# A low-rank product on TensorE: its second pass on half the contraction rows, both column halves side by side, with one operand transposed twice

## The chip, the core and the metric

One Trainium2 chip; the kernel runs on one of its NeuronCores. The metric is the device time of one execution in microseconds (us), a median over runs. TensorE's clock has two levels, 1.2 and 2.4 GHz; the profile gives the share that was granted.

## What is computed

The reference builds 48 tiles of 128 tokens by 1024 features (16 of them rows of an embedding table, 32 from a state-space kernel), and sends each through an attention block and a feed-forward block. Only the feed-forward block is touched here:

```python
gate_probs = softmax(xf @ gate_W.T)                 # 8 experts
weights, sel = top_k(gate_probs, 2)                 # normalised over the two
h = einsum('td,erd->ter', xf, A)                    # 8 experts x rank 8 = 64 numbers a token
h = h * (w_dense[:, :, None] * SCALING)
out = xf @ W_base.T + einsum('ter,eor->to', h, B)   # B seen as a 64 x 1024 matrix
```

The last product is the low-rank one: 128 tokens x 64 numbers, times 64 x 1024.

## The kernel before

Every float32 product is made from float16 halves. A value is split in a high half (its rounding to float16) and a low half (the rest), and three of the four partial products are added up in PSUM: high by high, high by low, low by high. `PASSES` in the PE program is that list. Each engine has its own program, and semaphores order them; the order of work is written out by hand. One step handles one tile `j` of 128 tokens, in a software pipeline: while tile `j` goes through attention and feed-forward, the projections q, k, v of tile `j + 1` are made.

The PE program of a step (`step`, line 1070) issues, in this order: the attention scores (`scores`, `attend`: 32 pairs of small matmuls, lines 1008 and 1009), in the later steps `tokgen` (line 986, which makes new tokens), three projection units (`project`, `unit`: 24 matmuls of 128 x 512 each, line 1000), the second `attend`, two more units, the transposes of the normalised rows (line 994), the sixth unit, the transposes of the tile after next, the gate product (line 1111: the gate and A together, 72 columns), and then the base product of the feed-forward block: `unit` for column half 0 into `pj[0]`, and for half 1 into `pj[1]`. Before the last three matmuls of half 1 the low-rank part comes in:

- VectorE (line 778 is the last of its small operations) has left the scaled hidden values in `hs2`, 128 tokens x (64 high halves, 64 low halves), and PE transposes all of it in one matmul with the identity (line 1127), into 128 partitions: rows 0 to 63 the high halves, rows 64 to 127 the low ones.
- ScalarE copies the result from PSUM to `hsT` (`copy_hidden`, line 924) and signals `hst_sb`.
- PE meanwhile does the last three base matmuls, waits for `hst_sb` and multiplies four times (line 1132), 128 x 512 each: for each column half once with `lb_split[:, 0]` (high halves of B) and once with `lb_split[:, 1]` (low halves). `lb_split` holds the 64 rows of B twice, in partitions 0 to 63 and 64 to 127, so one matmul over 128 rows adds the products of both halves of the hidden values: all four partial products are made.
- After each half PE signals `ffn`, and VectorE (`ffn_evac`, line 655) adds `pj[0]`, then `pj[1]`, to the tile.

`scores` of the next step waits for `hst_sb` among others, and the first projection of the step writes `pj[0]`, so it waits for `fev`, VectorE's signal after it has read it. `tokgen` is the one place where matmuls of 64 output columns stand: two of them, one for output partitions 0 to 63 and one for 64 to 127, alternate (line 986). Every other matmul of the steady steps has 128 rows and 128 stationary columns.

Of the kernel before, what the change touches and what calls it, by code (L numbers as in the profile page):

```python
# [16 lines left out]
F16 = mybir.dt.float16  # L17
# [3 lines left out]
ALU = mybir.AluOpType  # L21
ACT = mybir.ActivationFunctionType
AX = mybir.AxisListType

P = 128
# [6 lines left out]
HALF = 512  # L32
NE, RANK = 8, 8
NL = NE * RANK
# [33 lines left out]
def build_kernel(nc, craw, phase, abslog, consts, ids, table, wq, wk, wv, wb, bias, gate_a, lora_b, out):  # L68
    with ExitStack() as ctx:
        def sb(name, shape, dt):  # L70
            return ctx.enter_context(nc.sbuf_tensor(name, shape, dt))

        def sem(name):
            return ctx.enter_context(nc.semaphore(name))
# [3 lines left out]
        lb_split = sb("lb_split", [P, 2, D], F16)  # L78
# [4 lines left out]
        ident16 = sb("ident16", [P, P], F16)  # L83
# [21 lines left out]
        midx = sb("midx", [P, 8], U32)  # L105
        hsf = sb("hsf", [P, NL], F32)
        ssq = hsf[:, 0:4 * NQ].rearrange("p (n k) -> p n k", n=4)
        peak, spot = hsf[:, 16:17], hsf[:, 24:32]
        angles = sb("angles", [P, 4, NROW], F32)
        ph_w, ph_h, ph_l, al_in = (angles[:, i, :] for i in range(4))  # L110
        hs2 = sb("hs2", [P, 2, NL], F16)
        hsT = sb("hsT", [P, P], F16)
# [61 lines left out]
        pj = [ctx.enter_context(nc.psum_tensor(f"pj{i}", [P, HALF], F32)) for i in range(2)]  # L174
        ps_t = ctx.enter_context(nc.psum_tensor("ps_t", [P, D], F32))
        ps_a = ctx.enter_context(nc.psum_tensor("ps_a", [P, 2 * D], F32))
        ps_norm = (ps_a[:, D:2 * D], ps_t[:, :])
        ps_g = ps_a[:, 0:NE + NL]
        ps_g2 = ps_t[:, 0:NE + NL]
        ps_hs2 = ps_t[:, HALF:HALF + NL].bitcast(F16)  # L180
        pair = ps_a[:, :].rearrange("p (t s g) -> p t s g", s=2, g=32)
        ps_hs = ps_a[:, HALF:HALF + NL].bitcast(F16)


        names = """ids_in ph_in al_in bias_in gate_in lora_in const_in wq0_in wq1_in wk0_in wk1_in wv0_in wv1_in wb0_in wb1_in
# [8 lines left out]
        S = {n: sem("s_" + n) for n in names}  # L194
# [229 lines left out]
        def _(dve):  # L424
            v = nc.vector
# [252 lines left out]
            def step(j, s, ready, count, more=True):  # L678
# [70 lines left out]
                def mchain(ins):  # L749
                    cnt[0] += 1  # L750
                    ins.then_inc(S["moe_d"], 1)
                    dve.wait_ge(S["moe_d"], base + cnt[0])
# [4 lines left out]
                if early:  # L757
# [15 lines left out]
                mchain(v.tensor_tensor(hsf[:, :].rearrange("p (e r) -> p e r", e=NE),  # L773
                                       hidden.rearrange("p (e r) -> p e r", e=NE),
                                       w0[:, :, None].broadcast_to([P, NE, RANK]), ALU.mult))
                mchain(v.tensor_copy(hs2[:, 0, :], hsf[:, :]))
                assert cnt[0] == 14
                v.tensor_tensor(hs2[:, 1, :], hsf[:, :], hs2[:, 0, :], ALU.subtract).then_inc(S["hs_d"], 1)
                if more and not early:
                    low_v(j + 1)  # L780

# [23 lines left out]
        def _(act):  # L805
            a = nc.scalar
# [114 lines left out]

            def copy_hidden(j, src):
                act.wait_ge(S["hst_ps"], j + 1)
                a.activation(hsT[:, :], src, ACT.Copy).then_inc(S["hst_sb"], 1)  # L924

            def step(j, s, make, tok, more=True):
                last = isinstance(j, int) and j == NTILE - 1
# [9 lines left out]
                if last:  # L937
                    copy_hidden(j - 1, ps_hs2)
# [38 lines left out]
        def _(pe):  # L977
            t = nc.tensor
            PASSES = ((0, 0), (0, 1), (1, 0))

            def tokgen(q):

                pe.wait_ge(S["sv_done"], q + 1)
                for i4 in range(NI):
                    for r in range(2):
                        ins = t.matmul(ps_t[64 * r:64 * r + 64, 256 * i4:256 * i4 + 256],  # L986
                                       s_mat[:, (r * NI + i4) * NCH:(r * NI + i4 + 1) * NCH],
                                       v_mat[:, 256 * r:256 * r + 256], start=True, stop=True)
                ins.then_inc(S["tokgen_ps"], 1)
# [7 lines left out]
            def unit(dst, xT, w, half, stop, chunks=range(KC)):  # L997
                for k in chunks:
                    for a, (x, y) in enumerate(PASSES):
                        ins = t.matmul(dst, xT[:, x, k, :], w[:, k, y, HALF * half:HALF * (half + 1)],  # L1000
                                       start=(k == 0 and a == 0), stop=(stop and k == KC - 1 and a == 2))
                return ins
# [11 lines left out]
            def project(n, u, before=None, chunks=range(KC)):  # L1014

                if u == 0:
                    pe.wait_ge(S["x1_lo"], n + 1)
                if u < 2:
                    if before is not None:
                        pe.wait_ge(S["fev"], before + u)  # L1020
                else:
                    pe.wait_ge(S["evac"], 6 * n + u - 1)
                ins = unit(pj[u % 2][:, :], x1T, wsplit["qkv"[u // 2]], u % 2, True, chunks)
                if chunks[-1] == KC - 1:
                    ins.then_inc(S["proj"], 1)
# [8 lines left out]
            def spread_norm(n):  # L1034
                pe.wait_ge(S["sumsq"], NQ * (n + 1))
                spread(n + 1, ssq[:, n, :], NQ)
# [8 lines left out]
            for w in range(3):  # L1045
                if w > 0:
                    pe.wait_ge(S["evac"], 2 * w)
                for k in range(KC):
                    pe.wait_ge(S["wlo"], KC * w + k + 1)
                    for half in range(2):  # L1050
                        ins = unit(pj[half][:, :], x1T, wsplit["qkv"[w]], half, True, range(k, k + 1))
# [7 lines left out]
            def scores(j, ahead):  # L1059

                pe.wait_ge(S["dq_hi"], G * (j + 1))
                pe.wait_ge(S["dq_lo"], G * (j + 1))
                pe.wait_ge(S["k_lo"], j + 1)
                if not (isinstance(j, int) and j == 0):
                    pe.wait_ge(S["hs_d"], j - ahead)
                    pe.wait_ge(S["hst_sb"], j - ahead)
                    pe.wait_ge(S["c_both"], 2 * j)
                attend(kT2, "scores")

            def step(j, make, tok, more=True):  # L1070
                first = isinstance(j, int) and j == 0

                last = isinstance(j, int) and j == NTILE - 1
                early = isinstance(j, int) and j == NTILE - 2
                if not last:
                    scores(j, 0)
                if more:
                    pe.wait_ge(S["x1_lo"], j + 2)
                if first:
                    spread_norm(3)  # L1080
                if tok:
                    tokgen(j - (NTEXT - 2))
                if more:
                    for u in range(3):
                        project(j + 1, u, None if first else 2 * j - 1)

                pe.wait_ge(S["dv_hi"], G * (j + 1))
                pe.wait_ge(S["dv_lo"], G * (j + 1))
                pe.wait_ge(S["p_lo"], j + 1)
                pe.wait_ge(S["s_both"], 2 * j + 2)  # L1090
                attend(pT2, "ctx_ps")
                if more:
                    project(j + 1, 3)
                    project(j + 1, 4)
                if tok:
                    pe.wait_ge(S["h_tok"], j - (NTEXT - 3))
                transposes(j, "xn2", "x2t_ps")
                if more:
                    project(j + 1, 5)
                pe.wait_ge(S["x2_lo"], j + 1)  # L1100
                if make:
                    transposes(j + 2, "xn1", "x1t_ps")

                if early:
                    scores(j + 1, 1)
                else:
                    pe.wait_ge(S["c_both"], 2 * j + 2)
                gate, turned = (ps_g2, ps_hs2) if early else (ps_g, ps_hs)
                for k in range(KC):
                    for a, (x, y) in enumerate(PASSES):  # L1110
                        ins = t.matmul(gate, x2T[:, x, k, :], ga_split[:, y, k, :],  # L1111
                                       start=(k == 0 and a == 0), stop=(k == KC - 1 and a == 2))
                ins.then_inc(S["gate_ps"], 1)
                if more:
                    pe.wait_ge(S["evac"], 6 * j + 11)
                else:
                    pe.wait_ge(S["fev"], 2 * j - 1)
                if first:
                    pe.wait_ge(S["wlo"], 4 * KC)
                unit(pj[0][:, :], x2T, wsplit["b"], 0, False)  # L1120
                if more:
                    pe.wait_ge(S["evac"], 6 * j + 12)
                else:
                    pe.wait_ge(S["fev"], 2 * j)
                unit(pj[1][:, :], x2T, wsplit["b"], 1, False, range(KC - 1))
                pe.wait_ge(S["hs_d"], j + 1)
                t.transpose(turned, hs2[:, :, :].rearrange("p s e -> p (s e)"), ident16[:, :]).then_inc(S["hst_ps"], 1)  # L1127
                unit(pj[1][:, :], x2T, wsplit["b"], 1, False, range(KC - 1, KC))
                pe.wait_ge(S["hst_sb"], j + 1)
                for half in range(2):  # L1130
                    for y in range(2):
                        ins = t.matmul(pj[half][:, :], hsT[:, :], lb_split[:, y, HALF * half:HALF * (half + 1)],  # L1132
                                       start=False, stop=(y == 1))
                    ins.then_inc(S["ffn"], 1)

            step(0, True, False)
# [57 lines left out]
```

## Time and profile before

| | before |
|---|---|
| median of 3 runs | 2528.7 us (2528.62 to 2529.46) |
| profiled execution | 2529.38 us |
| its span, first to last instruction | 2527.6 us |
| what lies around the span | 1.8 us |
| granted TensorE clock, mean over the span | 0.986 |
| PE busy | 2421.4 us, 96% |
| VectorE busy | 1901.5 us, 75% |
| ScalarE busy | 1431.9 us, 57% |
| steps | 48 |

The profile is of one execution. PE counts a matmul from its start to the modelled end of its results, so successive matmuls overlap in the record: the distance of two starts tells what one costs a full PE, the duration tells when a reader can begin. PEld is the load of the stationary operand, which can run beside the matmul before it. A chain of waits follows the end of the program back, at each step to what released it.

### The profile page before, as it was taken

Reading aid. Unit: us, or ns where it says so; the run is one execution under the profiler, and the core shown is the slowest. Engines: PE = TensorE matmul, PEld = TensorE weight load, DVE = VectorE, ACT = ScalarE, POOL = GpSimd, SP = SyncE. Lnnn points to the kernel's source line nnn. Section 1 sums busy time; section 2 is a strip of 40 time slices with the busy share of each in tenths; the row PEclk is TensorE's granted clock in tenths of the full one; section 3 lists DMA queues with packets and bytes.
Section 4 is the critical chain, followed back from the end, with each engine's and each line's share of the span. In section 5 each row is a group of like instructions: output and inputs, shape, how many; then the busy total and the mean of one; then the engine's idle time right before and its main releaser. Section 6 shows DMA issues by size and latency. Waiting matters only on the chain.

```text
span 2527.6 us, 44646 instructions
## 1 busy us (share of the span) xinstructions
PE 2421.4 (96%) x18052; PEld 1256.8 (50%) x18052; DVE 1901.5 (75%) x2724; ACT 1431.9 (57%) x1584; POOL 637.3 (25%) x700
## 2 busy tenths in 40 slices
PE   3689999999999999999999999999999999999996
PEld 1245555555555555555555555555555555555553
DVE  6677777777777777777777777777778777877775
ACT  4756666665654555555545554655465546554653
POOL 1014544441102321132113211322132212221200
PEclk9799999999999999999999999999999999999998
DMA  7000000000000000000000000000000000000000
GB/s 307 1 17 22 21 34 30 21 21 32 23 20 29 12 15 12 20 12 15 12 20 12 15 12 20 12 15 12 18 13 15 12 14 17 15 12 12 16 9 18
DMA packets 21781, 60.71 MB, mean 24 GB/s; under 512 B 2928, under 2 KB 11248, under 8 KB 20720
## 3 DMA queue, kind: packets, MB, share of 16 engines
q1 hardware_dynamic: 19440, 51.89, 5.4%
q0 software_dynamic: 2304, 8.39, 1.0%
q8 instruction: 15, 0.25, 0.0%
q14 instruction: 22, 0.18, 0.0%
HBM read 32.75 MB, written 27.53 MB: 24 GB/s over the span
## 4 chain that ended last, share of the span: by engine, by line
PE 72%; DVE 14%; issue 9%; ACT 3%; POOL 2%; DMA 1%; DVEq 0%; POOLq 0%; ACTq 0%
PE pj L1000 58%; PE ps_a L1008 4%; PE ps_t L994 3%; PE ps_t L986 2%; DVE area L514 2%; DVE stat L494 2%; PE ps_a L1009 2%; PE pj L1132 1%; PE ps_a L1111 1%; DVE area L712 1%; POOL area L401 1%; DVE area L595 1%; DVE area L519 1%; DVE area L715 1%; DVE area L691 1%
## 5 line engine op out<-in xcount | busy, mean ns | idle before, releaser
L1000 PE MATMUL pj<-area 128*128 128x512 f16 x9216 | 2037.6, 381 | 24.7 <-DVE area L595 17.0
L1000 PEld LDWEIGHTS pj<-area 128*128 128x128 f16 x9216 | 892.6, 98 | 1084.4 <-issue 47.3
L401 POOL TENSOR_TENSOR area<-area,smax 128x1024 f32<-128x1024 f32 x48 | 91.8, 1912 | 1282.4 <-DVE smax L676 1282.4
L860 ACT ACTIVATE area<-d_hi 32x1024 f16<-32x1024 f16 x384 | 403.2, 1050 | 7.2
L860 ACT ACTIVATE area<-area 32x1024 f16<-32x1024 f16 x380 | 400.6, 1054 | 9.3
L514 DVE STREAM_TRANSPOSE area<-pj 128x512 f32<-128x512 f32 x288 | 307.8, 1070 | 23.7 <-PE pj L1000 15.7
L519 DVE SCALAR_TENSOR_TENSOR area<-area,biasT 128x1024 f32<-128x1024 f32 x144 | 205.7, 1428 | 5.2
L845 ACT ACTIVATE area<-ps_a 128x512 f32<-128x512 f32 x192 | 114.4, 597 | 162.8 <-PE ps_a L1009 162.8
L655 DVE SCALAR_TENSOR_TENSOR area<-pj,fac,area 128x512 f32<-128x512 f32 x96 | 67.7, 746 | 175.8 <-PE pj L1132 175.7
L924 ACT ACTIVATE hsT<-ps_a 128x128 f16<-128x128 f16 x47 | 13.0, 277 | 317.5 <-PE ps_a L1127 317.5
L1008 PEld LDWEIGHTS ps_a<-area 128*128 128x128 f16 x3072 | 177.7, 96 | 15.4 <-issue 7.8
L1008 PE MATMUL ps_a<-area 128*128 128x64 f16 x3072 | 182.8, 190 | 1.4 <-issue 1.4
L1009 PE MATMUL ps_a<-area 128*128 128x32 f16 x3072 | 181.6, 178 | 0.0
L1009 PEld LDWEIGHTS ps_a<-area 128*128 128x128 f16 x3072 | 173.7, 96 | 9.4
L838 ACT ACTIVATE area<-ps_t 128x1024 f16<-128x1024 f32 x96 | 98.2, 1023 | 129.7 <-PE ps_t L994 128.6
L376 POOL TENSOR_SCALAR rs<-mv 128x1 f32<-128x1 f32 x96 | 52.0, 542 | 472.1 <-DVE mv L498 472.0
L947 ACT ACTIVATE area<-area 128x1024 f16<-128x1024 f32 x47 | 49.7, 1057 | 203.5 <-DVE area L519 203.5
L994 PE MATMUL ps_t<-const_sb,area 128*128 128x128 f32 x768 | 103.8, 279 | 28.5 <-DVE area L502 17.7
L494 DVE BATCH_NORM_STATS2 stat<-area 128x6 f32<-128x512 f32 x192 | 123.0, 682 | 6.7 <-DMA area<-in_table,idx_all 5.0
L693 DVE TENSOR_TENSOR area<-area 128x1024 f16<-128x1024 f32 x48 | 84.3, 1757 | 53.9 <-ACT area L936 53.9
L502 DVE TENSOR_SCALAR area<-area,mv,rs 128x1024 f32<-128x1024 f32 x96 | 80.4, 838 | 56.5 <-POOL rs L379 56.5
L507 DVE TENSOR_TENSOR area<-ps_t,area 128x1024 f16<-128x1024 f32 x96 | 116.9, 1218 | 4.3 <-ACT area L838 3.8
(177 smaller groups left out, 2202.3 us busy)
## 6 DMA issues: line engine op xcount, KB each, us to landing
out_rows<-area SPq DMA_DIRECT2D x48, 512.0 KB, 2.6
area<-in_wq SPq DMA_DIRECT2D x2, 2048.0 KB, 13.4
area<-in_wk SPq DMA_DIRECT2D x2, 2048.0 KB, 24.5
area<-in_wv SPq DMA_DIRECT2D x2, 2048.0 KB, 33.3
area<-in_wb SPq DMA_DIRECT2D x2, 2048.0 KB, 41.6
area<-in_craw SPq DMA_DIRECT2D x32, 128.0 KB, 2.1
power_tables<-area SPq DMA_DIRECT2D x8, 288.0 KB, 2.1
area<-power_tables SPq DMA_DIRECT2D x32, 72.0 KB, 1.9
```

Source lines behind the costliest of these rows:

```text
L401: g.tensor_tensor(out=p3, in0=p3, in1=srec[:, :, None].broadcast_to([P, 32, 32]), op=ALU.mult) .then_inc(S["pnorm"], 1)
L494: ins = v.bn_stats(stat[:, w, 6 * k:6 * k + 6], h_buf[slot][:, HALF * k:HALF * (k + 1)])
L507: v.tensor_tensor(xT[:, 1, :, :].rearrange("p k t -> p (k t)"), ps_t[:, :], xT[:, 0, :, :].rearrange("p k t -> p (k t)"), ALU.subtract).th ...
L514: v.transpose(dst, pj[u % 2][:, :].rearrange("p (b t) -> p b t", t=32)).then_inc(S["evac"], 1)
L519: v.scalar_tensor_tensor(t3, t3, QKV_DOWN, biasT[:, w, :][:, None, :].broadcast_to([P, 32, 32]), ALU.mult, ALU.add).then_inc(S["biased"], 1)
L838: a.activation(xT[:, 0, :, :].rearrange("p k t -> p (k t)"), ps_t[:, :], ACT.Copy).then_inc(S[done], 1)
L845: a.activation(dst.rearrange("p (t g) -> p t g", g=32)[:, tt, :], pair[:, tt, 1, :], ACT.Copy)\
L860: a.activation(diag[q, part, :, q], src[q, :].rearrange("p (t b) -> p t b", b=32), ACT.Copy)\
L994: ins = t.transpose(ps_t[:, P * k:P * (k + 1)], xn[:, P * k:P * (k + 1)], ident)
L1000: ins = t.matmul(dst, xT[:, x, k, :], w[:, k, y, HALF * half:HALF * (half + 1)], start=(k == 0 and a == 0), stop=(stop and k == KC - 1 and ...
L1008: t.matmul(ps_a[:, 64 * tt:64 * tt + 64], diag[:, 0, tt, :], moving[:, :, cols], start=True, stop=False)
L1009: ins = t.matmul(ps_a[:, 64 * tt + 32:64 * tt + 64], diag[:, 1, tt, :], moving[:, 0, cols], start=False, stop=True)
```

## The change

The two halves in `hs2` change places: the low halves come first, the high halves second. The transpose then gives low halves in rows 0 to 63 and high halves in rows 64 to 127. A second transpose, of the high halves alone, gives them in rows 0 to 63 of the next 128 columns; ScalarE copies it with an instruction of its own into `hsT_hi`, which lies over `hsf`. The first pass stays (both column halves over 128 rows, high halves of B). The second pass has only the high halves of the hidden values by the low halves of B: column half 0 from rows 0 to 63, column half 1 from rows 64 to 127. The product of the two low halves is no longer made. The signal for column half 0 now comes after the third matmul.

```diff
+        hsT_hi = hsf[:, :].bitcast(F16)
...
-        ps_hs2 = ps_t[:, HALF:HALF + NL].bitcast(F16)
+        ps_hs2 = ps_t[:, HALF:HALF + 2 * NL].bitcast(F16)
...
-        ps_hs = ps_a[:, HALF:HALF + NL].bitcast(F16)
+        ps_hs = ps_a[:, HALF:HALF + 2 * NL].bitcast(F16)
...
-                mchain(v.tensor_copy(hs2[:, 0, :], hsf[:, :]))
+                mchain(v.tensor_copy(hs2[:, 1, :], hsf[:, :]))
                 assert cnt[0] == 14
-                v.tensor_tensor(hs2[:, 1, :], hsf[:, :], hs2[:, 0, :], ALU.subtract).then_inc(S["hs_d"], 1)
+                v.tensor_tensor(hs2[:, 0, :], hsf[:, :], hs2[:, 1, :], ALU.subtract).then_inc(S["hs_d"], 1)
...
             def copy_hidden(j, src):
                 act.wait_ge(S["hst_ps"], j + 1)
-                a.activation(hsT[:, :], src, ACT.Copy).then_inc(S["hst_sb"], 1)
+                a.activation(hsT[:, :], src[:, 0:P], ACT.Copy)
+                a.activation(hsT_hi[0:NL, :], src[0:NL, P:2 * P], ACT.Copy).then_inc(S["hst_sb"], 1)
...
                 pe.wait_ge(S["hs_d"], j + 1)
-                t.transpose(turned, hs2[:, :, :].rearrange("p s e -> p (s e)"), ident16[:, :]).then_inc(S["hst_ps"], 1)
+                t.transpose(turned[:, 0:P], hs2[:, :, :].rearrange("p s e -> p (s e)"), ident16[:, :])
+                ins = t.transpose(turned[0:NL, P:2 * P], hs2[:, 1, :], ident16[:, :])
+                ins.then_inc(S["hst_ps"], 1)
                 unit(pj[1][:, :], x2T, wsplit["b"], 1, False, range(KC - 1, KC))
                 pe.wait_ge(S["hst_sb"], j + 1)
                 for half in range(2):
-                    for y in range(2):
-                        ins = t.matmul(pj[half][:, :], hsT[:, :], lb_split[:, y, HALF * half:HALF * (half + 1)],
-                                       start=False, stop=(y == 1))
+                    t.matmul(pj[half][:, :], hsT[:, :], lb_split[:, 0, HALF * half:HALF * (half + 1)],
+                             start=False, stop=False)
+                for half, (left, rows) in enumerate(((hsT_hi, slice(0, NL)), (hsT, slice(NL, P)))):
+                    ins = t.matmul(pj[half][:, :], left[rows, :], lb_split[rows, 1, HALF * half:HALF * (half + 1)],
+                                   start=False, stop=True)
                     ins.then_inc(S["ffn"], 1)
```

How the instructions stand, first on PE at the end of a step of the loop (`hs` is `hs2`, and where the stationary operand is `hsT_hi` the row names `hsf`, over which it lies). Before:

```order
L1000 MATMUL pj<-area 128x512 x20
L1127 MATMUL ps_a<-ident,hs 128x128 [waits s_hs_d]
L1000 MATMUL pj<-area 128x512 x3
L1132 MATMUL pj<-lb_split,hsT 128x512 [waits s_hst_sb]
L1132 MATMUL pj<-lb_split,hsT 128x512 x3
```

And with the change, where the same code stands two to six lines further down:

```order
L1002 MATMUL pj<-area 128x512 x20
L1129 MATMUL ps_a<-ident,hs 128x128 [waits s_hs_d]
L1130 MATMUL ps_a<-ident,hs 64x128
L1002 MATMUL pj<-area 128x512 x3
L1135 MATMUL pj<-lb_split,hsT 128x512 [waits s_hst_sb]
L1135 MATMUL pj<-lb_split,hsT 128x512
L1138 MATMUL pj<-lb_split,hsf 128x512
L1138 MATMUL pj<-lb_split,hsT 128x512
```

The second transpose stands between the first and the three base matmuls, and two of the four low-rank matmuls are those over 64 rows. ScalarE, the second place, at the same point of a step (`moe` is the gate's exponential ahead of it, `ps_a` the PSUM that holds the transposes and then the scores). Before:

```order
L959 ACTIVATE moe<-moe 128x8
L924 ACTIVATE hsT<-ps_a 128x128
L845 ACTIVATE area<-ps_a 128x512 x2
```

And with the change:

```order
L961 ACTIVATE moe<-moe 128x8
L925 ACTIVATE hsT<-ps_a 128x128
L926 ACTIVATE hsf<-ps_a 64x128
L846 ACTIVATE area<-ps_a 128x512 x2
```

One copy is added behind the first, and `hst_sb`, which the first low-rank matmul waits for, comes from the second.

## Rows read from the trace of the kernel before

**Rows 1.** The page: busy time by engine, and the chain that ended last
```profile
PE 2421.4 (96%) x18052; PEld 1256.8 (50%) x18052; DVE 1901.5 (75%) x2724; ACT 1431.9 (57%) x1584; POOL 637.3 (25%) x700
PE 72%; DVE 14%; issue 9%; ACT 3%; POOL 2%; DMA 1%; DVEq 0%; POOLq 0%; ACTq 0%
```
**Rows 2.** Chain of waits through a late step: start us, us, what
```profile
1412.79 9.71 PE pj L1000 x45
1423.21 0.86 PE pj L1132 x4
```
**Rows 3.** Busy time by engine in one late step: us, then PE, PEld, DVE, ACT, POOL
```profile
1422.34:1473.00 50.66, 50.57 (x382) 26.39 (x381) 38.76 (x54) 28.13 (x31) 12.60 (x11) 1.00 0.04 14
```
**Rows 4.** Chain of waits through the end of an early step: start us, us, what
```profile
223.20 0.86 PE pj L1132 x4
...
225.84 0.60 ACT area L845
...
226.47 0.70 DVE area L663
```
**Rows 5.** Timeline, end of a late step: start us, us, engine, line, what [idle before]
```profile
1422.34 0.22 PE L1127 MATMUL ps_a<-ident,hs 128*128 128x128 f16 x1
...
1422.40 0.81 PE L1000 MATMUL pj<-area 128*128 128x512 f16 x3
1422.60 0.28 ACT L924 ACTIVATE hsT<-ps_a 128x128 f16<-128x128 f16 x1 [7.43 <-PE ps_a L1127]
1422.92 0.65 PEld L1132 LDWEIGHTS pj<-lb_split,hsT 128*128 128x128 f16 x4 [0.21 <-ACT hsT L924]
1423.04 1.03 PE L1132 MATMUL pj<-lb_split,hsT 128*128 128x512 f16 x4
1423.68 0.75 DVE L655 SCALAR_TENSOR_TENSOR area<-pj,fac,area 128x512 f32<-128x512 f32 x1 [3.67 <-PE pj L1132]
```
**Rows 6.** Groups of PE matmuls by shape, whole program
```profile
L1000 PE MATMUL pj<-area 128*128 128x512 f16 x9216 | 2037.6, 381 | 24.7 <-DVE area L595 17.0 <-DVE area L514 7.7
L986 PE MATMUL ps_t<-area 128*64 128x256 f32 x512 | 62.3, 385 | 0.0
```
**Rows 7.** Timeline of PE into and out of line 986, narrow windows
```profile
1425.61 0.19 PE L1008 MATMUL ps_a<-area 128*128 128x64 f16 x1
1425.64 0.18 PE L1009 MATMUL ps_a<-area 128*128 128x32 f16 x1
1425.75 0.65 PE L986 MATMUL ps_t<-area 128*64 128x256 f32 x4
...
1427.09 0.39 PE L986 MATMUL ps_t<-area 128*64 128x256 f32 x2
...
1427.31 0.39 PE L986 MATMUL ps_t<-area 128*64 128x256 f32 x2
1427.63 0.39 PE L1000 MATMUL pj<-area 128*128 128x512 f16 x1
```
**Rows 8.** Loads of the stationary operand by shape: line 1000 and line 986
```profile
L1000 PEld LDWEIGHTS pj<-area 128*128 128x128 f16 x9216 | 892.6, 98 | 1084.4 <-issue 47.3 <-DVE area L514 8.2 <-DVE area L595 0.3
L986 PEld LDWEIGHTS ps_t<-area 128*64 128x64 f32 x512 | 33.9, 136 | 15.0
```
**Rows 9.** Line 924 over the program, and two ScalarE copies in a row
```profile
L924 ACT ACTIVATE hsT<-ps_a x47: 277/277/278, 173.3 to 2522.0; 128x128 f16<-128x128 f16 x47
...
1399.26 2.14 ACT L860 ACTIVATE area<-area 32x1024 f16<-32x1024 f16 x2
L860 ACT ACTIVATE area<-area 32x1024 f16<-32x1024 f16 x380 | 400.6, 1054 | 9.3
```
**Rows 10.** Timeline of step 46, where the copy comes late
```profile
2491.21 0.13 PEld L1132 LDWEIGHTS pj<-lb_split,hsT 128*128 128x128 f16 x2 [1.86 <-ACT hsT L924]
2491.21 1.04 PE L1132 MATMUL pj<-lb_split,hsT 128*128 128x512 f16 x2 [0.96 <-ACT hsT L924]
```
**Rows 11.** Timeline of the last step's end
```profile
2523.07 1.41 DVE L655 SCALAR_TENSOR_TENSOR area<-pj,fac,area 128x512 f32<-128x512 f32 x2 [7.10 <-PE pj L1132]
```

## The prediction

> **What bounds the kernel now.** I read the page first: PE is busy 96% of the span and is 72% of the chain that ended last [rows 1]. The mean hides stages, so I looked at one late step by itself: of 50.66 us PE is busy 50.57 [rows 3], and its chain of waits is PE from end to end: 45 base matmuls in 9.71 us, then the four low-rank ones in 0.86 [rows 2]. What is put on PE's path there, or taken from it, counts in full. In the early steps the chain leaves PE after the four low-rank matmuls and goes on, behind the first scores, through ScalarE and VectorE (line 845, line 663) [rows 4]. The changed place, the end of the step ahead of the scores, lies on the chain in both kinds of step, so I count 48 steps alike. All this is at a granted clock of 1.00, the upper level [rows 3].
>
> Next, the timeline of the changed place [rows 5]. I count from the start of the transpose, 1422.34. The next matmul starts 0.06 later, which is what the transpose costs PE. Its result ends after 0.22; ScalarE starts 0.04 after that, at +0.26, and copies for 0.28; 0.04 to 0.05 later, at +0.58, the load for the first low-rank matmul begins, and that matmul starts at +0.70. This is exactly three slots of 0.216 after +0.06 (four low-rank matmuls take 0.86, so a slot is 0.216): PE loses nothing now. But the load's group shows 0.21 of waiting for line 924, and a load must come ahead of its matmul: the copy has only about 0.1 us to spare (+0.58 against +0.70).
>
> **What the change costs, step by step.** Edits with one answer first: in `hs2` the halves change places, with the same two VectorE instructions, 0. The wider views of PSUM, 0. Column half 0 is signalled after the third matmul, where it was the second; VectorE (line 655) has idled for 3.67 us when its signal comes, 0.64 after the first low-rank matmul starts [rows 5]. What could become late is line 663 of the early steps, its next work on the chain, at 226.47, over 3 us behind that matmul [rows 4]. With the signal at +0.96 behind it (below) and 1.41 for both halves [rows 11] VectorE is free at +2.37. Covered with 0.9 to spare, 0; without the cover it would cost 0.32 a step.
>
> *Second transpose.* By itself it costs PE one more slot like the first, 0.06. But it has 64 output columns, and the only such matmuls here are line 986. Going into them, a row of line 1009 starts 0.03 after its forerunner, yet the first of line 986 starts 0.11 after the last of line 1009; going out, the last pair starts at 1427.31, one slot is 0.22 (1427.09 to 1427.31), and line 1000 starts at 1427.63, 0.32 later [rows 7]. So each border costs 0.08 to 0.10, though between matmuls of equal shape the sum of slots leaves nothing. The Trainium skill, TensorEngine Tiling (Array Packing), section Tiling Modes, has as a rule that a change of tiling mode, not of the tile, drains the engine; this speaks against the change, and the trace agrees (0.10 a border). By that page's speedup table alone, without the rule, the second pass would gain up to a slot a step, which is rival 2. I take 0.10 a border. The second transpose then starts at +0.06 + 0.10 = +0.16 and ends at +0.38.
>
> *Second copy.* ScalarE starts 0.04 later, at +0.42. Two copies in a row take 2.14 against 1.05 each [rows 9], so they do not overlap and leave 0.02 to 0.03 between them. The new one has as many elements per partition as the first, 0.28 [rows 9]. The end is +0.42 + 0.28 + 0.02 + 0.28 = +1.00, the load begins 0.05 later, and where a load comes late its matmul starts with it (2491.21 both) [rows 10]: +1.04 to +1.05, for +0.70 before. PE itself would be ready at +0.16 + 0.06 + 0.10 + 3 x 0.216 = +0.97, so the copy ends last. I take **+0.34** a step. Bounds: with no borders at the transpose everything comes 0.10 earlier and the sum is +0.24; with a load of the 64 columns as slow as that of line 986, 0.136 against 0.098 [rows 8], it is at most +0.39.
>
> *Second pass.* Before: four slots, 0.86. The pair of line 986 shows what two halves of the array do: two records together last 0.39, one alone 0.385, and pair follows pair in one slot of 0.22 [rows 6, 7], so two matmuls run in the time of one. They are column halves and float32; for row halves the trace has nothing nearer, and the two new ones write to different buffers (`pj[0]`, `pj[1]`). After: two slots, a border 0.10, one slot for the pair plus 0.01, a border 0.10 into the scores: 0.43 + 0.10 + 0.23 + 0.10 = 0.86. The slot saved is paid back by the two borders: **0.00**. Bounds: no borders, -0.21; borders and no overlap, +0.21. I take the value in between since the rows show both the overlap and the borders, at the same instructions.
>
> *Ends.* In the last step VectorE's two evacuations (0.75 and then the rest of 1.41) close the program [rows 11]. They wait for the first `ffn`: before 0.64 after the first low-rank matmul [rows 5], now two slots, a border and 0.38 + 0.04 later, 0.95 to 0.96: +0.32 once. In step 46 the transpose is early and the copy late, so only the second copy adds, 0.30 for 0.34.
>
> **Sum.** 48 x (0.34 + 0.00) + 0.32 = 16.6 us on the profiled execution's 2529.4 (span 2527.6 and 1.8 around it), or 2546.0. That execution is 0.7 above the median of the runs, 2528.7, so the median should be 2545.3; I give 2545, 0.65% slower. About 0.2%, 5 us, is what a measurement of this kernel can tell from no change.
>
> **Rivals.**
> 1. *The second transpose changes no mode*, since its outputs start at partition 0 as an ordinary matmul's. +0.24 a step: 48 x 0.24 + 0.32 = 12, 2541. For it: nothing here shows a 64-column float16 matmul. Against: line 986's lower member starts at partition 0 too, and runs beside its partner. Chance 0.12.
> 2. *The two row halves need no border.* Then the second pass is three slots, -0.21 a step: 48 x 0.13 + 0.1 = 6, 2535, chance 0.09; if the transpose has no border either, 48 x 0.03 = 1.5, 2530, not slower, chance 0.05. The table in that page of the Trainium skill, which gives two row tiles up to twice the rate, would alone make it this one. Against: 0.10 at both borders of line 986.
> 3. *The pair does not run side by side*, so the change does not do what it says, and PE pays four slots and the borders: +0.55 a step, 48 x 0.55 + 0.5 = 27, 2555. For it: two row halves feed the same output partitions, which line 986's pair does not. Chance 0.10.
> 4. *Faster.* The place is the wait of the first low-rank matmul for `hst_sb`, at line 1134 of the changed code. If the two ScalarE copies overlapped almost wholly, as both are small and mostly fixed time (0.28 for 128 elements against 1.05 for 1024), and no border existed, PE would pay 0.06 for the transpose and save 0.21: -0.15 a step, 48 x 0.15 = 7, 2521.5. It decides from the point where the second copy ends less than 0.2 after the first would have. Against: 0.02 to 0.03 between copies in rows 9, never an overlap. Chance 0.04.
>
> **The numbers.** The forecast has 0.60, the rivals 0.12, 0.14 (0.09 and 0.05), 0.10 and 0.04. The range reaches down over rivals 1 and the first of 2, to 2534, and up to 2552, for borders or loads of 0.05 more each (0.15 a step is 7 us); rival 3, rival 4 and the second of rival 2 are left out, 0.19. Faster by over 0.2%: 0.04, rival 4. Within: 0.05, the second of rival 2. Slower: 0.91.
>
> **What the new profile would show.** From the start of the first transpose to that of the first low-rank matmul of a late step 1.04 (0.70 before), with two ScalarE copies of 0.28 behind each other, and the load waiting for the second. The second transpose 0.16 after the first, and the base matmul 0.16 behind it. The two matmuls over 64 rows 0.01 apart, 0.31 to 0.32 behind the one ahead, and the scores 0.32 behind them. The step 51.0 long, for 50.66. It would be wrong if the second transpose followed at 0.06 (rival 1), if the pair came 0.22 after the matmul ahead (rival 2), if its members were 0.22 apart (rival 3), or if the scores' end or a wait on VectorE took up the shift in the early steps, which would leave these at 49.4 and take up to 12 x 0.34 = 4 us off.

## The result, and the profile after

| | before | after |
|---|---|---|
| median of 5 runs each | 2528.62 us | 2542.19 us |
| ratio, 95% interval | | 1.0053 (1.004 to 1.0066) |
| profiled execution, span | 2529.38, 2527.6 | 2542.81, 2541.0 |
| granted clock, mean | 0.986 | 0.986 |

The changed kernel is 13.6 us slower by the medians, 13.4 by the profiled executions. The prediction was 2545 with a range of 2534 to 2552. The windows view over a late step of the changed kernel (from one first transpose to the next: length, then PE, PEld, DVE, ACT and POOL busy, the granted clock, DMA):

```profile
1428.81:1479.76 50.95, 50.87 (x384) 26.25 (x382) 38.72 (x54) 28.30 (x32) 12.61 (x11) 1.00 0.04 14
```

A step is 50.95 long, for 50.66 [rows 3]: +0.29. The spans differ by 13.4, which is 0.28 for each of the 48 steps. PE is as full as before, the clock the same; VectorE and POOL do what they did. The chain of waits of the changed kernel through the end of a late step:

```profile
1419.26 9.71 PE pj L1002 x45
1428.97 0.06 PE ps_a L1129
1429.03 0.17 PE ps_a L1130
1429.20 0.75 PE pj L1002 x3
1429.96 0.43 PE pj L1135 x2
1430.39 0.32 PE pj L1138
```

Before, the same place of the chain, between the two lines of [rows 2], was:

```profile
1422.50 0.06 PE ps_a L1127
1422.56 0.65 PE pj L1000 x3
```

The chain is PE alone; ScalarE's copies are not on it. What is new in it is 0.17 for the second transpose and 0.10 in the three base matmuls (0.75 for 0.65). The low-rank matmuls, 0.86 before, are 0.43 + 0.32 = 0.75 up to the end of the pair's slot, behind which one more border follows (a border is the time lost where the shape of the matmuls changes). The timeline of the same place, to be held against [rows 5]:

```profile
1428.81 0.22 PE L1129 MATMUL ps_a<-ident,hs 128*128 128x128 f16 x1
1428.96 0.11 PEld L1130 LDWEIGHTS ps_a<-ident,hs 128*64 128x64 f16 x1 [0.26 <-issue]
1428.96 0.24 PE L1130 MATMUL ps_a<-ident,hs 128*64 128x128 f16 x1
...
1429.14 0.82 PE L1002 MATMUL pj<-area 128*128 128x512 f16 x3
1429.24 0.28 ACT L925 ACTIVATE hsT<-ps_a 128x128 f16<-128x128 f16 x1 [7.60 <-PE ps_a L1130]
1429.41 0.26 ACT L926 ACTIVATE hsf<-ps_a 64x128 f16<-64x128 f16 x1
1429.72 0.17 PEld L1135 LDWEIGHTS pj<-lb_split,hsT 128*128 128x128 f16 x2 [0.26 <-ACT hsf L926]
1429.79 0.59 PE L1135 MATMUL pj<-lb_split,hsT 128*128 128x512 f16 x2
...
1430.32 0.39 PE L1138 MATMUL pj<-lb_split,hsf 64*128 64x512 f16 x1
1430.33 0.39 PE L1138 MATMUL pj<-lb_split,hsT 64*128 64x512 f16 x1
...
1430.64 0.20 PE L1010 MATMUL ps_a<-area 128*128 128x64 f16 x1
```

The second transpose starts 0.15 after the first, and the base matmul 0.18 after it. Its load begins in the same hundredth as the matmul (1428.96 both), while the load of the transpose before the change began 0.21 ahead: at this change of shape no load runs ahead. Whether the 0.10 of a border is the array emptying or the load that starts late, no run here separates. ScalarE's second copy starts 0.17 after the first, while that one still runs for 0.11 by the record. The first low-rank matmul starts at 1429.79, 0.98 after the first transpose, written +0.98 (before +0.70). The pair's members start 0.01 apart, 0.31 behind the second low-rank matmul (1429.79 + 0.22 = 1430.01), and the scores 0.32 behind them. From the first low-rank matmul to the scores it is 0.85, before 0.86.

The early steps pay the same. Timelines of the first transpose in the second and the thirteenth step, before:

```profile
222.33 0.22 PE L1127 MATMUL ps_a<-ident,hs 128*128 128x128 f16 x1
763.83 0.22 PE L1127 MATMUL ps_a<-ident,hs 128*128 128x128 f16 x1
```

And with the change:

```profile
221.94 0.22 PE L1129 MATMUL ps_a<-ident,hs 128*128 128x128 f16 x1
766.67 0.22 PE L1129 MATMUL ps_a<-ident,hs 128*128 128x128 f16 x1
```

The shift goes from -0.39 to +2.84, so 3.23 over 11 early steps, 0.29 a step.

### The profile page after: what moved, and what is told of

It is laid out like the page before. It is cut to its first block, busy times and chain, and to the rows that moved or that the text cites. A ratio compares the mean times of both kernels' runs of the same rounds, so it can differ in the third digit from the quotient of the medians.

```text
span 2541.0 us, 44790 instructions
## 1 busy us (share of the span) xinstructions
PE 2434.6 (96%) x18100; PEld 1250.4 (49%) x18100; DVE 1901.2 (75%) x2724; ACT 1439.5 (57%) x1632; POOL 638.2 (25%) x700
## 4 chain that ended last, share of the span: by engine, by line
PE 72%; DVE 14%; issue 9%; ACT 3%; POOL 2%; DMA 1%; DVEq 0%; POOLq 0%; ACTq 0%
PE pj L1002 58%; PE ps_a L1010 4%; PE ps_t L996 3%; PE ps_t L988 2%; DVE area L515 2%; DVE stat L495 2%; PE ps_a L1011 2%; PE ps_a L1113 1%; DVE area L713 1%; POOL area L402 1%; DVE area L596 1%; DVE area L520 1%; DVE area L716 1%; DVE area L692 1%; PE pj L1135 1%
## 5 line engine op out<-in xcount | busy, mean ns | idle before, releaser
L839 ACT ACTIVATE area<-ps_t 128x1024 f16<-128x1024 f32 x96 | 98.3, 1024 | 128.7 <-PE ps_t L996 127.5
```

The lines of the kernel that those rows point to most:

```text
L839: a.activation(xT[:, 0, :, :].rearrange("p k t -> p (k t)"), ps_t[:, :], ACT.Copy).then_inc(S[done], 1)
```

## The experiments

The theory after reading the trace: **the slot that the pair saves is paid back by its own two borders, and the loss is the second transpose with two more borders; the second copy costs nothing here, since it overlaps the first and PE is ready later than it.** Rivals: the loss lies in the pair's borders; or in the copies; or in the second transpose whatever its shape. The first four ran on one chip, with 2528.91 for the kernel before; their times are medians.

**wide_turn.** The same change, with a transpose that changes no shape.

```diff
-        hs2 = sb("hs2", [P, 2, NL], F16)
+        hs2 = sb("hs2", [P, 3, NL], F16)
...
+            v.memset(hs2[:, 2, :], 0.0)
...
-                ins = t.transpose(turned[0:NL, P:2 * P], hs2[:, 1, :], ident16[:, :])
+                ins = t.transpose(turned[:, P:2 * P], hs2[:, 1:3, :].rearrange("p s e -> p (s e)"), ident16[:, :])
```

(To make room for it, seven small tiles became columns of one.)

> The changed kernel, but the second transpose is 128 columns wide (a third slot of zeros behind the high halves, so that its 128 outputs are high halves and zeros); the copy and the pair stay. Theory (the second transpose costs its slot of 0.056 and two borders of 0.10 because it has 64 output columns, and the second ScalarE copy starts 0.17 after the first): start to start 0.056 for 0.149 and 0.056 for 0.176 around it, then the second copy ends last and the first low-rank matmul starts 0.80 after the first transpose (0.98 in the changed kernel, 0.70 before). That is 0.18 x 48 = 8.7 us less than the changed kernel: 2533.5. Rival (the second transpose costs this for being a further PSUM write with its own load, whatever its width): 2542.

Measured: 2534.24, ratio 1.0021 (1.0011 to 1.003), +5.3 on the kernel before, and 8.3 less than the changed kernel has over its own. The timeline:

```profile
1422.75 0.22 PE L1131 MATMUL ps_a<-ident,hs 128*128 128x128 f16 x1
1422.81 0.22 PE L1132 MATMUL ps_a<-ident,hs 128*128 128x128 f16 x1
1422.87 0.81 PE L1004 MATMUL pj<-area 128*128 128x512 f16 x3
...
1423.55 0.60 PE L1137 MATMUL pj<-lb_split,hsT 128*128 128x512 f16 x2
```

The second transpose now costs a slot, 0.06, and the first low-rank matmul starts at +0.80. It has more outputs and takes less time, so the cost was in the 64-column shape and not in the work. The rival that a second transpose costs this whatever its width is out. Here the copies do end last (PE would be ready at 1422.87 + 0.65 = 1423.52).

**wide_turn_four_slots.** As wide_turn, the second pass again over 128 rows.

```diff
-                for half, (left, rows) in enumerate(((hsT_hi, slice(0, NL)), (hsT, slice(NL, P)))):
-                    ins = t.matmul(pj[half][:, :], left[rows, :], lb_split[rows, 1, HALF * half:HALF * (half + 1)],
+                for half in range(2):
+                    ins = t.matmul(pj[half][:, :], hsT[:, :], lb_split[:, 1, HALF * half:HALF * (half + 1)],
```

> As wide_turn, and the second pass as before the change: two matmuls over all 128 rows of hsT, one for each column half, no 64-row matmuls; the second copy is made and waited for, but not read. Theory (the pair takes one slot of 0.216, and its two borders of 0.10 give back what it saved, 0.850 against 0.864 from the first low-rank matmul to the scores): 48 x 0.014 = 0.7 us more than wide_turn, 2534. Rival (the pair is worth a slot once nothing else disturbs): 10 us more, 2544. Rival (borders cost more than the trace shows, for instance in the scores behind): less than wide_turn by several us.

Measured: 2533.77, ratio 1.0019 (1.001 to 1.0028): the same as wide_turn, where the theory had 0.7 more, which the intervals can't tell apart. With and without the pair the time is the same within the intervals: the pair is worth nothing, and costs nothing.

**pair_alone.** The other way round: the pair, without the second transpose and copy that feed it. So column half 0 gets low by low halves in place of high by low.

```diff
-                a.activation(hsT[:, :], src[:, 0:P], ACT.Copy)
-                a.activation(hsT_hi[0:NL, :], src[0:NL, P:2 * P], ACT.Copy).then_inc(S["hst_sb"], 1)
+                a.activation(hsT[:, :], src[:, 0:P], ACT.Copy).then_inc(S["hst_sb"], 1)
...
-                ins = t.transpose(turned[0:NL, P:2 * P], hs2[:, 1, :], ident16[:, :])
...
-                for half, (left, rows) in enumerate(((hsT_hi, slice(0, NL)), (hsT, slice(NL, P)))):
+                for half, (left, rows) in enumerate(((hsT, slice(0, NL)), (hsT, slice(NL, P)))):
```

> The pair of 64-row matmuls without the second transpose and the second copy. Column half 0 is multiplied from rows 0 to 63 of hsT, which hold the low halves, so in it high halves by low halves of B is left out and low by low stands in its place. Theory: 0.70 from the transpose to the first low-rank matmul as before, the pair's members 0.003 apart, 0.31 behind the matmul ahead and 0.32 ahead of the scores: 0.850 for 0.864, so 48 x -0.014 + 0.3 at the end = 2528.3, no change. Rival (the changed kernel's loss lies in the pair's borders): some us slower than before.

Measured: 2528.78, ratio 1.0001 (0.9991 to 1.001). The timeline:

```profile
1421.83 0.59 PE L1133 MATMUL pj<-lb_split,hsT 128*128 128x512 f16 x2
1422.35 0.39 PE L1136 MATMUL pj<-lb_split,hsT 64*128 64x512 f16 x2
1422.67 0.20 PE L1009 MATMUL ps_a<-area 128*128 128x64 f16 x1
```

Two matmuls together last 0.39, as long as one, and from 1421.83 to 1422.67 it is 0.84 (0.85 in the changed kernel). By both runs the whole loss is outside the pair.

**copy_alone.** The kernel before, with the second copy and nothing else.

```diff
-                a.activation(hsT[:, :], src, ACT.Copy).then_inc(S["hst_sb"], 1)
+                a.activation(hsT[:, :], src, ACT.Copy)
+                a.activation(hsT_hi[0:NL, :], src[0:NL, :], ACT.Copy).then_inc(S["hst_sb"], 1)
```

> The kernel before, with a second ScalarE copy of the 64 upper rows of the transposed block into hsf behind the first, and hst_sb signalled by the second; nothing reads it. No second transpose, no 64-row matmuls. Theory (the second copy starts 0.17 after the first and lasts 0.26): the copies end at +0.69 after the transpose's start, the load begins at +0.74 and the first low-rank matmul starts at 0.745 to 0.765 for 0.703: +2 to +3 us, 2531. Rival, the prediction's (they do not overlap, 0.28 + 0.02 + 0.28): load at +0.89, matmul at 0.89, +0.19 x 48 = 9 us, 2537.6.

Measured: 2531.59, ratio 1.0009 (1.0 to 1.0018), +2.7. The timeline:

```profile
1423.27 0.22 PE L1129 MATMUL ps_a<-ident,hs 128*128 128x128 f16 x1
1424.01 1.04 PE L1134 MATMUL pj<-lb_split,hsT 128*128 128x512 f16 x4
...
1423.52 0.28 ACT L925 ACTIVATE hsT<-ps_a 128x128 f16<-128x128 f16 x1 [7.43 <-PE ps_a L1129]
1423.70 0.26 ACT L926 ACTIVATE hsf<-ps_a 64x128 f16<-64x128 f16 x1
```

The second copy starts 0.18 after the first, and the first low-rank matmul at +0.74, for +0.70. So the second copy costs 0.04 at the first low-rank matmul (2.7 us in all, 0.06 a step), where the prediction's way of counting copies would have made it 0.19 a step, 9 us: that price is refuted here by itself, without the rest of the change.

**same_rows** and **wide_turn_early** ran on another chip, with 2529.22 for the kernel before. same_rows is pair_alone with both halves from the same rows:

```diff
-                for half, (left, rows) in enumerate(((hsT, slice(0, NL)), (hsT, slice(NL, P)))):
+                for half, (left, rows) in enumerate(((hsT, slice(NL, P)), (hsT, slice(NL, P)))):
```

> As pair_alone, but both 64-row matmuls take rows 64 to 127 (high halves by low halves of B for both column halves), so the second transpose and copy are not needed and only low by low is left out. Theory (two matmuls run together only where they use different rows of the array): the second starts a slot of 0.216 after the first, not 0.003; from the first low-rank matmul to the scores 0.43 + 0.10 + 0.43 + 0.10 = 1.06 for 0.863 before, +0.20 x 48 + 0.2 = 10 us, 2538.7. Rival (it is being 64 rows high, not lying in different rows, that halves the cost): 2528.5.

Measured: 2538.68, ratio 1.0038 (1.0024 to 1.0051), +9.5. The timeline:

```profile
1427.76 0.60 PE L1136 MATMUL pj<-lb_split,hsT 64*128 64x512 f16 x2
1428.30 0.20 PE L1009 MATMUL ps_a<-area 128*128 128x64 f16 x1
```

The two now last 0.60 together and take two slots; a matmul of 64 rows is as dear as one of 128. Only different rows run side by side. It also shows what a pair with both borders would lose without its overlap, which was rival 3.

wide_turn_early moves the transposes three base matmuls ahead:

```diff
-                unit(pj[1][:, :], x2T, wsplit["b"], 1, False, range(KC - 1))
+                unit(pj[1][:, :], x2T, wsplit["b"], 1, False, range(KC - 2))
...
-                unit(pj[1][:, :], x2T, wsplit["b"], 1, False, range(KC - 1, KC))
+                unit(pj[1][:, :], x2T, wsplit["b"], 1, False, range(KC - 2, KC))
```

> As wide_turn, with both transposes three base matmuls earlier, so six of them (1.3 us) stand between the transposes and the first low-rank matmul. Theory: both copies are hidden, and what is left of the change is one transpose slot of 0.056 less the pair's 0.014 a step, and 0.3 at the end: 48 x 0.042 + 0.3 = 2.3, 2531.2. Rival (the copies, or the pair behind them, cost something else that no cover hides): 2533.5 or more.

Measured: 2531.15, ratio 1.0008 (0.9999 to 1.0017), +1.9. So of wide_turn's 5.3 the wait for the copies is 2 to 3 (3.4 by the two runs, which are from two chips; about 2 by the +0.80, as PE would have been ready at +0.76, two slots of 0.056 and three of 0.216 behind), and the rest is mostly the transpose's slot. This is the best form of the change that I found, and it does not beat the kernel before.

**place_16_16, place_24_8.** These two and the next two ask what lets ScalarE's copies overlap. In `place` of the kernel before:

```diff
-                    a.activation(diag[q, part, :, q], src[q, :].rearrange("p (t b) -> p t b", b=32), ACT.Copy)\
-                        .then_inc(S[done], 1)
+                    src3 = src[q, :].rearrange("p (t b) -> p t b", b=32)
+                    a.activation(diag[q, part, 0:16, q], src3[:, 0:16, :], ACT.Copy)
+                    a.activation(diag[q, part, 16:32, q], src3[:, 16:32, :], ACT.Copy).then_inc(S[done], 1)
```

> The kernel before, with each ScalarE copy of 32 x 1024 elements (line 860) made in two of 512 elements a partition; only the second signals. It asks what lets two copies overlap. Theory (a copy of up to 512 elements a partition lets the next one start about 0.10 before its own recorded end, as the 512-element one of line 845 and the 128-element one of the changed kernel did; one of 1024 leaves a gap of 0.025): inside a pair the second starts 0.10 before the first ends. Rival (it is PSUM as the source, or all 128 partitions): a gap of 0.025 inside the pair too. No time is expected of it; ScalarE gets 0.2 us a copy more at most.

> As place_16_16, with 768 and 256 elements. If the first of a pair overlaps here as well, the border lies above 768 elements; if it leaves the gap of 0.025, it lies between 512 and 768. In either case the next copy behind the 256-element one starts 0.10 before its end, if it has not to wait.

Measured: 2529.91 and 2529.99, one execution each, for 2529.22 before. In place_16_16 the second copy of a pair starts 0.09 before the end of the first, as expected, and behind it there is a gap of 0.03. ScalarE in place_24_8, where line 861 copies 768 elements and signals nothing, and line 862 copies 256 and signals:

```profile
1445.39 0.83 ACT L861 ACTIVATE area<-d_hi 32x768 f16<-32x768 f16 x1
1446.12 0.40 ACT L862 ACTIVATE area<-d_hi 32x256 f16<-32x256 f16 x1
1446.55 0.84 ACT L861 ACTIVATE area<-d_hi 32x768 f16<-32x768 f16 x1
```

Line 862 starts 0.10 before line 861 ends (1446.12 against 1446.22), and behind line 862 there is a gap of 0.03, though it is the smaller one. My theory, a limit by size, is refuted. What differs between the two copies is the signal, so the next run tries that on the changed kernel.

**first_copy_signals.**

```diff
-                a.activation(hsT[:, :], src[:, 0:P], ACT.Copy)
+                a.activation(hsT[:, :], src[:, 0:P], ACT.Copy).then_inc(S["hst_a"], 1)
```

> The changed kernel, with the first of the two ScalarE copies adding to a semaphore of its own that nobody waits for. Theory (of two copies the second overlaps the first by 0.10 if the first signals nothing, whatever its size, since 512 and 768 elements did so in place_16_16 and place_24_8 and only signalling copies left 0.025): the second copy starts 0.30 after the first (0.174 in the changed kernel), the copies end at +0.99, the load begins at +1.04 and the first low-rank matmul with it, for 0.98: +0.06 x 48 = 2.7 us on the changed kernel, 2545. This is the step as the prediction had it. Rival (small copies from PSUM overlap, signal or not, as line 845's did): 2542.3, the second copy 0.174 after the first.

Measured: 2542.1 against 2529.2, ratio 1.0052 (1.0038 to 1.0065), as the changed kernel. The timeline:

```profile
1428.26 0.28 ACT L925 ACTIVATE hsT<-ps_a 128x128 f16<-128x128 f16 x1 [7.60 <-PE ps_a L1130]
1428.44 0.26 ACT L926 ACTIVATE hsf<-ps_a 64x128 f16<-64x128 f16 x1
```

The overlap stays, 0.10. The signal alone does not decide; this theory fell too, and the prediction's step (+1.04) does not come back by it.

**small_from_sbuf.** Behind the copy of the kernel before:

```diff
+                a.activation(hsT_hi[0:NL, :], ident16[0:NL, :], ACT.Copy).then_inc(S["hst_a"], 1)
+                a.activation(hsT_hi[NL:P, :], ident16[NL:P, :], ACT.Copy).then_inc(S["hst_a"], 1)
```

> The kernel before, with two more ScalarE copies of 64 x 128 elements behind the one of line 924, both from SBUF (the identity) into hsf, each adding to a semaphore that nobody waits for. What lets a signalling copy be overlapped is open: the small ones from PSUM were (line 845, 512 elements; first_copy_signals, 128), those of 256 to 1024 from SBUF and of 1024 from PSUM were not. If the source decides, the first extra copy starts 0.10 before the end of line 924's and the second 0.025 after the end of the first; if the size decides, both start 0.10 before. No time is expected of it, as both lie in ScalarE's idle time ahead of the scores.

Measured, one execution each: 2528.78 for 2528.74 before.

```profile
1421.03 0.28 ACT L925 ACTIVATE hsT<-ps_a 128x128 f16<-128x128 f16 x1 [7.43 <-PE ps_a L1130]
1421.20 0.30 ACT L926 ACTIVATE hsf<-ident 64x128 f16<-64x128 f16 x1
1421.52 0.31 ACT L927 ACTIVATE hsf<-ident 64x128 f16<-64x128 f16 x1
```

Behind the copy from PSUM the next starts 0.11 before its end; behind the equally small one from SBUF there is a gap of 0.02. Both signal. That would fit a rule by the source, but two places on record contradict it. The first is in this same run, a step's second copy of 512 elements from PSUM, which signals:

```profile
1424.28 0.60 ACT L846 ACTIVATE area<-ps_a 128x512 f32<-128x512 f32 x1 [0.28 <-PE ps_a L1012]
1424.91 2.14 ACT L861 ACTIVATE area<-d_hi 32x1024 f16<-32x1024 f16 x2
```

Here a gap of 0.03 follows, where the same pair overlapped in the kernel before (its lines stand in the next section). The second is step 46 of the kernel before:

```profile
2489.94 1.06 ACT L936 ACTIVATE area<-area 128x1024 f16<-128x1024 f32 x1 [4.52 <-DVE area L691]
2490.90 0.26 ACT L924 ACTIVATE hsT<-ps_t 128x128 f16<-128x128 f16 x1
2491.18 2.13 ACT L860 ACTIVATE area<-area 32x1024 f16<-32x1024 f16 x2
```

All three signal. Behind line 936, from SBUF with 1024 elements, the next starts 0.10 before its end (2491.00); behind line 924, from PSUM with 128, there is a gap of 0.02. So neither size nor signal nor source decides by itself, and what does stays open.

## Why the prediction held, and where it missed

- *What bounds the kernel, and that every step pays alike.* Held: +0.28 to 0.29 in the late steps and 0.29 in the early ones, so no slack took it up. The cover for the later signal of column half 0 held too: in the early steps the chain still goes from ScalarE's copy straight to VectorE.
- *Second transpose: a slot and two borders.* Held: starts at +0.15 and +0.33 (forecast +0.16 and +0.32). wide_turn removes the borders and 8.3 us with them. Rival 1, no border at the transpose, is out.
- *Second copy: it does not overlap the first, so that it ends last and the first low-rank matmul starts at +1.04.* **This step failed.** The copies start 0.17 apart and overlap by 0.10; the second takes 0.26, not 0.28. The load that waits for it begins at +0.91, and what ends last is PE, at +0.98. The term was +0.34 a step and is +0.28; the 0.06 x 48 = 2.9 us are nearly all of the gap between the 16.6 forecast and the 13.4 measured. With PE's own +0.97, which the prediction had worked out as well, its sum would have been 48 x 0.27 + 0.32 = 13.3. I had taken the gap from two 1024-element copies in a row, and passed over a pair of another kind in the same trace. The timeline of ScalarE in the kernel before:

```profile
1425.86 0.60 ACT L845 ACTIVATE area<-ps_a 128x512 f32<-128x512 f32 x1 [0.28 <-PE ps_a L1009]
1426.35 2.12 ACT L860 ACTIVATE area<-d_hi 32x1024 f16<-32x1024 f16 x2
```

Line 845 reads PSUM and ends at 1426.46; line 860 starts at 1426.35, 0.11 before. As line 924 in step 46 leaves a gap of 0.02, the trace showed both, and an overlap of 0.10 should have been a bound of the term; the prediction had only an almost complete overlap, in rival 4. The Trainium skill, ScalarE: Activation LUTs, section What ACT_TABLE_LOAD costs, says that ACTIVATEs back to back overlap by about 93 ns. The copies that signal nothing agree with it (0.09 to 0.10); behind signalling ones there are both, overlaps of 0.10 and gaps of 0.02 to 0.03, and for the gaps the measurement decides.
- *Second pass: 0.00.* Held. It is 0.85 for 0.86, and the pair runs together. Rival 2 had the rate right, 0.39 for two, and the borders take it back. The Trainium skill, TensorEngine Tiling (Array Packing), section Tiling Modes, has the rule that a change of tiling mode drains the engine; the trace agrees in that each of the four changes of shape that the change puts into a step costs about 0.10 (0.09 to 0.12). wide_turn_four_slots and pair_alone show both ways that nothing is left. Rival 3, two members one behind the other, is what same_rows looks like, and the changed kernel does not.
- *The ends.* Held for the last step, where the timeline of the changed kernel has:

```profile
2535.54 0.59 PE L1135 MATMUL pj<-lb_split,hsT 128*128 128x512 f16 x2
...
2536.49 1.41 DVE L656 SCALAR_TENSOR_TENSOR area<-pj,fac,area 128x512 f32<-128x512 f32 x2 [8.03 <-PE pj L1138]
```

VectorE starts 0.95 after the first low-rank matmul, for 0.63 or 0.64 before: +0.31 to +0.32 once. For step 46 the forecast had +0.30 from the second copy; from the first transpose to the first low-rank matmul it is 2.57 for 2.40, so +0.17 at most, as the copies overlap there too.
- *Rival 4, faster,* rested on the copies overlapping almost wholly, and they overlap by 0.10 only, and on there being no border, which is not so. It wanted both.

Had the copies not overlapped at all, the step would by the forecast's sum still have paid only 0.06 more, which no run tried: the borders of the transpose put PE itself at +0.98, so most of the copy was hidden behind a loss of PE's own. That is why a missed term moved the sum little: that the forecast came within 3 us in spite of it is in part luck.

## What to carry to other kernels

Before matmuls are packed into halves of the array, count how often its shape changes: here each change cost 0.10 us, and a pair of 512 columns saves one slot of 0.216, so one isolated pair ended even, and the 64-column transpose that fed it was loss. A filler that keeps the full shape (zeros in the unused columns) was cheaper than the smaller operation. When pricing two instructions in a row, look at every kind of pair that the trace has, not only the most frequent; where they disagree, as here (0.10 of overlap or 0.02 of gap), both are bounds of the term.

## What the runs showed that was not expected

- A 64-column transpose costs 0.15 + 0.18 - 0.06 = 0.27 us of PE among full-shape matmuls, the same one padded to 128 columns 0.06.
- ScalarE's next instruction starts about 0.10 before the recorded end of a copy that signals nothing (128 elements from PSUM, 512 and 768 from SBUF). Behind a copy that signals it starts either 0.10 before the end or 0.02 to 0.03 after it, and one and the same pair, 512 elements from PSUM and then 1024 from SBUF, does the one in the kernel before and the other in small_from_sbuf. What decides stays open.
